# Opening and mixed stage in one block: zero fills, stores, row buffers and chunk positions rearranged

**Profiler page.** How to read it: one execution, slowest core, us unless ns; L and a number is a source line. 1 busy time by engine, 2 the same in 40 slices (tenths; PEclk the granted TensorE clock), 3 DMA queues, 4 the chain that set the end, 5 groups by cost and what they waited for, 6 DMA issues and landing times. The chain is left out here.

```text
span 3055.7 us, 51982 instructions; the slowest of 8 cores (3012.4 to 3055.7 us)
## 1 busy us (share of the span) xinstructions
PE 2509.2 (82%) x13834; PEld 1196.3 (39%) x13834; DVE 1520.3 (50%) x2932; ACT 902.8 (30%) x1968; POOL 365.8 (12%) x1032
## 2 busy tenths in 40 slices
PE   7245899999999988878764848878788869999998
PEld 7222445544554533323221324434344423334343
DVE  3421434423433435545442827767677776457543
ACT  2111234433433320000000435545455535303520
POOL 1120000000000000000000113323233210011001
PEclk9997899999999979888887969999899989999999
DMA  6485568765954678999999372252423364245332
GB/s 214 176 185 139 109 138 163 140 133 133 175 123 118 127 158 155 176 187 192 192 180 317 102 158 83 84 118 84 118 84 104 124 210 147 89 165 200 118 120 101
DMA packets 131583, 445.99 MB, mean 146 GB/s; under 512 B 16340, under 2 KB 22100, under 8 KB 110184
## 3 DMA queue, kind: packets, MB, share of 16 engines
q0 software_dynamic: 31312, 188.76, 33.2%
q1 hardware_dynamic: 96552, 241.31, 24.0%
q10 hardware_dynamic: 3456, 12.58, 1.3%
HBM read 530.42 MB, written 71.57 MB: 197 GB/s over the span
## 5 line engine op out<-in xcount | busy, mean ns | idle before, releaser
L510 PE MATMUL psum<-mix_w,mix_hr 128*128 x1472 | 388.3, 412 | 113.8 <-DMA mix_w<-w2l 63.9
L510 PE MATMUL psum<-mix_w,mix_xgT 128*128 x1472 | 357.9, 387 | 15.5 <-DMA mix_w<-w1l 15.3
L1073 DVE TENSOR_TENSOR mix_acc<-mix_acc,psum 128x512 f32<-128x512 f32 x322 | 221.5, 688 | 218.3 <-PE psum L510 217.3
L510 PEld LDWEIGHTS psum<-mix_w,mix_hr 128*128 128x128 bf16 x1472 | 148.0, 103 | 340.4 <-issue 246.6
L1014 DVE COPY mix_hst<-psum 128x512 bf16<-128x512 bf16 x184 | 78.1, 425 | 362.8 <-PE psum L851 362.1
L1692 PE MATMUL psum<-xn,l1ffn_wq 128*128 128x512 bf16 x1024 | 234.9, 383 | 9.7 <-DVE l1ffn_wq L1764 9.7
L1723 PE MATMUL psum<-l1ffn_wq,l1ffn_h_g 128*128 128x512 bf16 x1024 | 232.1, 380 | 0.4 <-DVE l1ffn_s1s L1837 0.2
L1156 ACT ACTIVATE mix_h<-psum 128x512 bf16<-128x512 f32 x184 | 109.9, 597 | 352.3 <-PE psum L880 346.0
L510 PEld LDWEIGHTS psum<-mix_w,mix_xgT 128*128 128x128 bf16 x1472 | 138.9, 99 | 156.5 <-issue 29.5
L1117 ACT ACTIVATE mix_P<-psum,mix_nm 128x384 bf16<-128x384 f32 (+2 forms) x256 | 141.8, 559 | 152.0 <-DVE mix_nm L982 113.9
L1764 DVE SCALAR_TENSOR_TENSOR l1ffn_wq<-l1ffn_wf,thr_s,l1ffn_lo 128x1024 bf16<-128x1024 f32 x128 | 164.5, 1285 | 13.7 <-DVE l1ffn_lo L1762 0.5
(11 more groups left out here) (238 smaller groups left out, 3863.1 us busy)
## 6 DMA issues: line engine op xcount, KB each, us to landing
mix_w<-w1l POOLq DMA_DIRECT2D x64, 1024.0 KB, 36.5
mix_w<-w2l POOLq DMA_DIRECT2D x64, 1024.0 KB, 23.7
l1ffn_wf<-wfl SPq DMA_DIRECT2D x64, 512.0 KB, 4.5
l1ffn_wf<-wpl SPq DMA_DIRECT2D x64, 512.0 KB, 3.5
mix_hr<-h_sc SPq DMA_DIRECT2D x88, 256.0 KB, 34.9
h_sc<-mix_hst SPq DMA_DIRECT2D x40, 512.0 KB, 2.6
mix_xg<-xnT_sc SPq DMA_DIRECT2D x16, 1024.0 KB, 17.9
l1attn_tab<-rot SPq DMA_DIRECT2D x64, 256.0 KB, 3.7
```

The lines of the kernel that those rows point to most:

```text
L510: it = self.e.matmul(out, lhsT, ap, **kw)
L1073: e.tensor_add(a, a, ps).then_inc(ve.sem, ve.mark(("acc", s, u)))
```

**Timings so far.**

| | before |
|---|---|
| time, median of 3 runs | 3068.58 us (3067.48 to 3196.51) |
| profiled execution, time | 3057.27 us |
| its slowest core, span | 3055.7 us |
| other cores, span | 3012.4 to 3053.4 us |
| granted TensorE clock, mean of the eight cores | 0.936 to 0.948 |
| busy: TensorE / VectorE / ScalarE / GpSimd | 82% / 50% / 30% / 12% |

**Computes.**

```python
x = L0_attn_x                                  # (8, 2048, 1024), one of the 8 per core
xn = _layernorm(x, axis=-1)
# layer 0: windowed attention, 16 heads of 64, blocks of 256, each query sees 256 keys back
Q, K, V = xn @ q_w.T + q_b, xn @ k_w.T + k_b, xn @ v_w.T + v_b
attn = softmax(mask(Q K^T / 8)) V @ o_w.T + o_b
# layer 0: mixture of 8 experts, 1024 -> 4096 -> 1024, top 1
logits = xn @ Wr + br
idx = jnp.argmax(logits, axis=-1)
gate = softmax(logits)[idx]
ffn = gate * (gelu(xn @ W1[idx] + b1[idx], approximate=False) @ W2[idx] + b2[idx])
x = x + attn + ffn
# layer 1: retention and a ternary feed-forward (1024 -> 4096 -> 1024), not touched
xn = _layernorm(x, axis=-1)
x = x + L1_attn(xn) + L1_ffn(xn)
```

**Modification.** Front and mix become one block, so each engine goes on to its mix program without waiting for the others. Buffers are placed so that both fit: x has 8 buffers instead of 4, the order of the w2 buffers and the first w1 buffer shift, and the normalized tokens lie elsewhere. The zero fills go from the sync queue, after all x loads, to GpSimd's queue, in three parts held back by the router matmuls. The first activation store goes between the x loads; the first two groups of transposed activations and the q, k and v weights are loaded within the opening, and w1 tiles 0 to 3 before the scatter, 4 to 7 behind it. The bias tiles load and split early. The gathered rows have four buffers. The chunks stand at steps 23, 39, ..., 103, 115 and 127. The output projection takes tiles 8 to 15 first.

```diff
-    xt = [st.at("x%d" % s, K.XRES + s * 4096, 1024, F32) for s in range(4)]
-    xTt = [st.at("xT%d" % s, K.XRES + 16384 + s * 4096, 1024, F32) for s in range(4)]
-    xg = [st.at("xg%d" % s, K.XRES + 32768 + s * 8192, 8 * 512) for s in range(2)]
-    xtok = K.xn
-    zero = st.buf("zero", 1024)
+    xt = [st.at("x%d" % s, K.XN + s * 4096, 1024, F32) for s in range(8)]
+    xTt = [st.at("xT%d" % s, K.POOL + 71680 + s * 4096, 1024, F32) for s in range(4)]
+    xtok = st.at("xtok", K.POOL, NT * 1024)
+    xg = [st.at("xg%d" % s, K.POOL + 32768 + s * 8192, 8 * 512) for s in range(2)]
+    bf2 = st.at("bf2", K.POOL + 49152, 1024, F32, 40)
+    zero = st.at("zero", K.POOL + 53248, 1024)
+    bf = st.at("bf", K.XRES + 49152, 4096, F32, 40)
+    brf = st.at("brf", K.XRES + 32768, 2048, F32)[64:97, :]
...
+        def store(g):
+            e.wait_ge(ve.sem, ve[("cp", 4 * g + 2)])
+            e.wait_ge(se.sem, se[("cp", 4 * g + 3)])
+            e.dma_start(K.xnT_sc[g], xg[g % 2]).then_inc(gst[g % 2].sem, gst[g % 2].mark(g))
+
         for name, dst in [("ident_bf", K.ident_bf), ("rcon", K.rcon), ("wrl", wr_s),
                           ("ones_f32", K.ones_f32)]:
             e.dma_start(dst, K.ins[name][:]).then_inc(cld.sem, cld.mark(name))
         for i in range(NT):
-            s = i % 4
-            if i >= 4:
-                e.wait_ge(se.sem, se[("xn", i - 4)])
-                e.wait_ge(ve.sem, ve[("bs", i - 4)])
+            s = i % 8
+            if i >= 8:
+                e.wait_ge(se.sem, se[("xn", i - 8)])
+                e.wait_ge(ve.sem, ve[("bs", i - 8)])
             e.dma_start(xt[s], K.x_in[i * 128:(i + 1) * 128, :]).then_inc(
                 xld[s].sem, xld[s].mark(i))
             if i >= 4:
                 e.wait_ge(pe.sem, pe[("lg", i - 4)])
-            e.dma_start(xTt[s], K.ins["xTl"][i]).then_inc(tld[s].sem, tld[s].mark(i))
+            e.dma_start(xTt[i % 4], K.ins["xTl"][i]).then_inc(tld[i % 4].sem, tld[i % 4].mark(i))
+            if i == 1:
+                for h in (0, 32):
+                    e.dma_start(bf[h:h + 8, :], K.ins["b1"][:]).then_inc(bld.sem, bld.mark(("b1", h)))
+                    e.dma_start(bf2[h:h + 8, :], K.ins["b2"][:]).then_inc(bld.sem, bld.mark(("b2", h)))
+                    e.dma_start(brf[h:h + 1, 0:1024], K.ins["v_b"][:]).then_inc(
+                        bld.sem, bld.mark(("vb", h)))
+                    e.dma_start(brf[h:h + 1, 1024:2048], K.ins["o_b"][:]).then_inc(
+                        bld.sem, bld.mark(("ob", h)))
+            if i == 13:
+                store(0)
         for name, dst in [("ones_bf", K.ones_bf), ("tri", tri), ("br_bc", br_s),
                           ("ident_f32", K.ident_f32), ("qkb", K.qkb),
                           ("lnw_lay", K.lnw), ("lnb_lay", K.lnb)]:
             e.dma_start(dst, K.ins[name][:]).then_inc(crt.sem, crt.mark(name))
-        e.wait_ge(po.sem, po["z"])
-        for h in (0, 32):
-            e.dma_start(bf[h:h + 8, :], K.ins["b1"][:]).then_inc(bld.sem, bld.mark(("b1", h)))
-            e.dma_start(bf2[h:h + 8, :], K.ins["b2"][:]).then_inc(bld.sem, bld.mark(("b2", h)))
-        for u in range(NU):
-            e.dma_start(K.xg_sc[u * 128:(u + 1) * 128, :], zero).then_inc(
-                zst.sem, zst.mark(u))
-        for g in range(4):
-            e.wait_ge(ve.sem, ve[("cp", 4 * g + 2)])
-            e.wait_ge(se.sem, se[("cp", 4 * g + 3)])
-            e.dma_start(K.xnT_sc[g], xg[g % 2]).then_inc(gst[g % 2].sem, gst[g % 2].mark(g))
+        store(1)
+        e.wait_ge(se.sem, se[("xn", 11)])
+        e.wait_ge(ve.sem, ve[("bs", 11)])
+        e.wait_ge(gst[0].sem, gst[0][0])
+        K.group(e, 0)
+        e.wait_ge(gst[1].sem, gst[1][1])
+        K.group(e, 1)
+        store(2)
+        store(3)
         e.wait_ge(gst[0].sem, gst[0][2])
         e.wait_ge(gst[1].sem, gst[1][3])
...
-        e.memset(K.b2hl, 0.0)
-        e.memset(bf, 0.0)
-        e.memset(bf2, 0.0).then_inc(po.sem, po.mark("z"))
+        e.memset(K.b2hl, 0.0).then_inc(po.sem, po.mark("z"))
+        e.wait_ge(po.sem, po["z"])
+        for u in range(NU):
+            if u % 8 == 0:
+                e.wait_ge(pe.sem, pe[("lg", 3 * u // 8 + 2)])
+            e.dma_start(K.xg_sc[u * 128:(u + 1) * 128, :], zero).then_inc(
+                zst.sem, zst.mark(u))
+        e.wait_ge(pe.sem, pe[("lg", 10)])
+        for n in "kqv":
+            e.dma_start(K.wqkv[n], K.ins[n + "wl"][0]).then_inc(K.qpre.sem, K.qpre.mark(n))
+        e.wait_ge(pe.sem, pe[("lg", 13)])
+        e.wait_ge(K.gld[0].sem, K.gld[0][0])
+        for m in range(4):
+            e.dma_start(K.w1t[m + 2], K.ins["w1l"][m]).then_inc(K.w1pre[0].sem, K.w1pre[0].mark(m))
         e.wait_ge(zst.sem, zst[NU - 1])
         e.wait_ge(ve.sem, ve["slot"])
         for i in range(NT):
@@ -305,7 +331,8 @@
                     ap=K.slot[:, i:i + 1], axis=0),
                 in_=xtok[:, i * 1024:(i + 1) * 1024], in_offset=None).then_inc(
                     scat.sem, scat.mark(i))
-        e.wait_ge(scat.sem, scat[NT - 1])
+        for m in range(4, 8):
+            e.dma_start(K.w1t[m + 2], K.ins["w1l"][m]).then_inc(K.w1pre[1].sem, K.w1pre[1].mark(m))
...
+    STEP = [16 * c + 23 for c in range(6)] + [115, NP - 1]
+    AFTER = {n: c for c, n in enumerate(STEP)}
+    ROWS = list(range(8, NT)) + list(range(8))
+    K.w1t, K.wqkv, K.gld = wt, w, gld
...
     def chunk_at(n):
-        return n // 16 if n % 16 == 7 else None
+        return AFTER.get(n)
+
+    def last_take(c):
+        done = [t for t in FIRST] + [t for n in range(STEP[c] + 1) for t in tasks(n)]
+        return [(owner(t), t) for t in done[-2:]]
+
+    def next_task(c):
+        return ORDER[len(FIRST) + sum(len(tasks(n)) for n in range(STEP[c] + 1))]
+
+    FOLLOWS = {next_task(c): c for c in range(8)}
+
+    def group(e, b):
+        if b < NB:
+            e.dma_start(xg[b % 2], K.xnT_sc[b % 4]).then_inc(gld[b % 2].sem, gld[b % 2].mark(b))
+
+    K.group = group
...
-        return (m + 8) % NW
+        return (m + 2) % NW
...
-        e.memset(brz, 0.0).then_inc(po.sem, po.mark("z"))
-        quarter(0)
-        for m in range(NW):
+        e.wait_ge(K.fse.sem, K.fse[("xn", NT - 1)])
+        for m in (8, 9):
             first(m)
         for c in range(8):
-            if c in (1, 3, 5):
-                e.wait_ge(pe.sem, pe[("q", 2 * c + 1, 1)])
-                quarter((c + 1) // 2)
+            if c in (0, 2, 4):
+                e.wait_ge(pe.sem, pe[("q", 2 * c + 3, 1)])
+                quarter(c // 2 + 1)
...
-                s = u % 2
-                if u >= 2:
-                    e.wait_ge(pe.sem, pe[("xt", u - 2)])
+                s = u % 4
+                if u >= 4:
+                    e.wait_ge(pe.sem, pe[("xt", u - 4)])
                 e.dma_start(xgr[s], K.xg_sc[u * 128:(u + 1) * 128, :]).then_inc(
                     rld[s].sem, rld[s].mark(u))
...
-        group(0)
         e.dma_start(edge, K.ins["edge"][:]).then_inc(eld.sem, eld.mark("edge"))
-        group(1)
-        units(0)
-        units(1)
         e.wait_ge(pe.sem, pe[("q", 0, 1)])
-        group(2)
+        group(e, 2)
         for b in range(NB):
             if b:
                 keep_attn(b - 1, 1)
+            c = chunk_at(8 * b + 3)
+            if c is not None:
+                keep_hidden(c)
...
+            if b == 1:
+                e.wait_ge(K.scat.sem, K.scat[NT - 1])
+                for u in range(4):
+                    units(u)
+            c = chunk_at(8 * b + 7)
+            if c is not None:
+                keep_hidden(c)
...
-                e.wait_ge(ald[kind].sem, ald[kind][b // 4])
-            if kind == "v" and x == 0 and b % 2 == 0 and b:
-                e.wait_ge(ve.sem, ve[("ht", (b - 2) // 2, NU - 1)])
+                if b // 4:
+                    e.wait_ge(ald[kind].sem, ald[kind][b // 4])
+                else:
+                    e.wait_ge(K.qpre.sem, K.qpre["v"])
+            if t in FOLLOWS:
+                e.wait_ge(ve.sem, ve[("ht", FOLLOWS[t], NU - 1)])
...
-            n0 = 16 * c + 7
+            n0 = STEP[c]
...
-        e.wait_ge(eld.sem, eld["edge"])
-        e.wait_ge(ve.sem, ve["brow"])
+        e.wait_ge(K.fse.sem, K.fse[("cp", NT - 1)])
         for t in FIRST:
             task(t)
+        e.wait_ge(K.fve.sem, K.fve["U1"])
+        R = UnitRegs(e, K.ei)
+        e.wait_ge(eld.sem, eld["edge"])
         scores(0)
...
+        def run(*programs):
+            te, vec, act, gp, sp = zip(*programs)
             with nc.Block() as block:
-                if te:
-                    block.tensor(te)
-                if vec:
-                    block.vector(vec)
-                if act:
-                    block.scalar(act)
-                if gp:
-                    block.gpsimd(gp)
-                if sp:
-                    block.sync(sp)
+                block.tensor(lambda e: [f(e) for f in te])
+                block.vector(lambda e: [f(e) for f in vec])
```

(11 more changed lines are left out.)

**Predicted.** Where the change acts first, TensorE was taken to wait on transfers, which also limit the second layer. The terms summed as 3069 - 55 - 28 + 24 = 3010 us, range 2970 to 3052.

**Outcome.** Change in run time: -2.6%.

The changed kernel takes 2989.14 us (median of 4 runs, 2984.52 to 3095.36), the one before 3068.03 us beside it on the same chip. The ratio is 0.9739 with a 95% interval of 0.9703 to 0.9776: 2.6% faster, about 80 us.

What follows compares the result with a forecast made beforehand.

Steps and rivals of the forecast that it cites:

- Term 1: Opening up to attention: x loads end near 103 us, routing 20 us later, attention near 135 us, 50 to 60 us earlier.
- Term 2: First expert chunk (chunk 0): its waits go, and part of its low clock, winning 25 to 35 us more.
- Term 3: Last chunks and second layer: later, closer chunks start the w2 stream about 28 us later; 20 to 28 us given back.
- The strongest way to the other side: Second layer loses 28 us in full, last chunk's 13 us wait adds, attention's clock falls; ends near 3075 us.

**Why the prediction was right, and where its terms were off.**

The forecast was 3010 us with a range of 2970 to 3052; the kernel took 2989.14 us. Side and range held, but 59 us were forecast and 79 us came, and two of the three terms were off.

**Main cause.** The gain lies ahead of the second expert chunk, and its largest single part is a buffer count. With two instead of four buffers for the gathered rows, all else of the change kept, the kernel took 3029.0 us, 36 us more; four buffers put into the old kernel alone brought 3068 us to 3041.26 us, 30 us less. With two buffers TensorE waited 26.5 us (six times up to 4.8 us) inside the first chunk (chunk 0), and the granted clock averaged 0.79 there against 1.00 after the change. The rest of the early gain is one of order: the first scores came at 167.1 us instead of 202.2 us, and w1 was there when chunk 0 asked for it.

**The clock.** In chunk 0 the same matmuls were busy for 78.87 us at a mean grant of 0.79, with 42 us of standstill among them, and for 64.88 us at 1.00 with hardly any. With the chunks put back at steps 7 to 119, TensorE stood for 21.2 us ahead of chunk 0 (until 210.4 us); the stretch in which it started again (206 to 213 us) was granted 0.50 (1.2 GHz), and from 220 us on it was 1.00. So a wait of TensorE cost more than its own length: 14 us of busy time on top of 42 us of waits. The Trainium skill, "TensorE: Matmul & The Clock Gate", Part 1, says that a gate lowers TensorE's clock to half after idleness; these rows agree.

**Term 1, attention 50 to 60 us earlier: its first projection came 67 us earlier, its scores only 35.** I had taken the first projection (189 us before) as the start of attention and put it near 135 us, 20 us of routing behind the end of the x loads. The last x tile was taken at 102.0 us and the first projection ran at 121.8 us, earlier than I thought. The step that failed is that the rest would move with it: from the first projection to the first scores, on which everything behind depends, it had been 13.1 us, and it became 45.3. TensorE stood three times in it. For 10.2 us it waited for VectorE, which had the routing until 135.9 us before it could take a projection's result; I had read when TensorE could begin and not which engine empties its banks. For 12.8 us it waited for ScalarE, but ScalarE and VectorE were themselves idle until 157.1 us, and no run tells why. And for 5.5 us it read the expert numbers into registers, which the kernel before had done while it stood at the boundary. On the four cores that did not have the second wait the scores came at 154 to 157 us, and these reads (143.9 to 153.9 us on core 5) were what stood before them. I had also charged the whole 65.3 us of TensorE's wait to the mask tile; 41.8 us of it were the block boundary, and 14.8 us the wait for the tile.

The opening itself hardly got shorter: routing was ready at 132.3 us, 134.6 before. What the early zero fills are worth alone no run shows.

**Term 2, 25 to 35 us in chunk 0: too small, it was 55** (120.7 to 65.6 us: 42 us of waits and 14 us of busy time at the low clock). The step that failed is the window: I had read the waits up to 300 us and found 12.5 us for rows, while the chunk ran until 349.6 us and waited 26.5 us. The two errors, 20 us too much and 27 us too little, nearly cancelled, which is luck. As measured on the two cores of the table the three terms add up to 67 us (35 + 55 - 23.5), and the cores differ by 72.0 us at the end.

**Term 3, 20 to 28 us given back by the late last chunks: right in size.** It was 23.5 us by the start of the second layer, of which 19.9 us are new waits for w1: the steps between the last chunks took 39 and 32 us, and I had worked out 43 us for the six loads that a chunk still needs. I had expected the loss mainly as less head start for w2; that wait did rise (63.9 to 80.0 us), but the wait for hidden rows fell (47.9 to 37.4 us), and the second layer took 515.4 us, 513.2 before (513.5 and 508.4 averaged over the eight cores).

**Were the later positions worth it?** No run shows a gain or a loss. With the chunks back at steps 7 to 119 and the rows asked for early the kernel took 2995.53 us (ratio 0.9757 against 0.9739, intervals overlapping). Chunk 0 then starts while the transfer engines are full (1.01 until 206 us) and stretches from 66 to 84 us; what the tail saves, the start pays. I had counted the w1 wait of chunk 0 (15.3 us) as won by the move; with the chunk at its old place it fell to 5.4 us all the same, since w1 was asked for earlier. The move is one of two ways that took the same time.

**The single block.** Split into two blocks, the changed kernel lost 53 us; with the eight w1 loads issued behind the boundary it lost 18 us (3007.92 us). At the block's end an instruction of GpSimd (DRAIN) ran for 47.2 us, until the w1 transfers issued inside had landed (191 us, 36 us after the last issue), and every engine waited for it; without them it ran for 14.5 us, until 3.4 us after the last issue, and the boundary opened at 156 us. So 18 us is what the missing boundary brings over a well-ordered pair of blocks, and the other 35 us is only what early loads would have cost inside one. That two-block kernel had its first scores at 176.8 us, 25.4 us ahead of the kernel before. 10.0 us of this is the boundary (155.6 against 165.6 us), most of it a faster scatter: GpSimd issued its 16 parts in 19.5 us, where it had needed 26.6 us before, with single issues of up to 4.3 us instead of 0.96 while VectorE split the bias tiles, which the change moves ahead. That is two things at the same time, not a test. The other 15.4 us come behind the boundary, where the projections' inputs were already loaded and no w1 loads stood ahead of small tiles (the mask tile had been waited for until 189 us).

**The strongest way to the other side** (3075 us: second layer 28 us later, and a falling clock in attention) did not come: the second layer absorbed the delay within 2 us (5 us averaged over the eight cores). The clock did fall at the start of attention (0.78 from 143 to 190 us, behind waits and stops), but steps 0 to 23 took 78.7 us, 78.1 before without the chunk among them, and from 190 to 312 us it was 1.00.

The three parts, row buffers 36 us, boundary 18 us and the rest of the order about 26 us, are differences of whole kernels and need not add exactly; their intervals leave about 13 us either way on the first and 15 us on the second. The last is the remainder of the 80 us, with the tail's 24 us already taken off. How much of it belongs to the early weights for q, k and v, to the earlier bias work or to the zero fills was not tried apart.

**What to carry to other kernels.**

When a group of units stalls at a regular beat with idle transfer engines, look at the queue that asks for its input: a request that stands behind a wait for an output comes late however fast the transfer is. Two more buffers were a small edit here and won 30 to 36 us. Read a stage's waits to its very end before sizing a term, and add the clock that the standstills cost. Before large loads are moved ahead of a block boundary, look at how long the DRAIN at its end runs: the boundary may wait for them. A wait that ends at a transfer can contain other things, here a boundary and register reads; look at what the engine's queue did in it before charging it to the transfer.

**What was not expected of the hardware.**

- A block's end waited for transfers that GpSimd had issued in it, though no line of the kernel waited for their semaphores: its DRAIN ran for 47.2 us, until 35.9 us after the last issue, when the share of the transfer engines had gone from 1.00 to 0.00. With the loads moved behind the boundary it ran for 14.5 us, until 3.4 us after the last issue.
- Reading 23 numbers into TensorE's registers took 8.6 us (158.2 to 166.8 us, median 0.31 us each), and the profile shows the idle time of TensorE behind them as "issue".
- A row tile of 256 KB lands in 3.6 us (median of the changed kernel between 100 and 350 us). In the kernel with the old chunk positions, asked for at 189.7 us under w1 traffic, the first held TensorE until 210.4 us, and the five of that stretch took 20.7 us to land (median). The Trainium skill, "DMA: Bandwidth & Descriptors", section "SWDGE vs HWDGE vs iDMA", says that GpSimd's and the other engines' transfers use different queues of the same transfer engines, served in turn. Sharing is what the row shows; being served in turn did not keep a small transfer short here.
- ScalarE started one 0.58 us copy 15.45 us late behind a releaser that the profile names only as "remote", and VectorE its next one 19.9 us late, while the transfer engines were at 1.02 (143 to 190 us). Both wait for TensorE's semaphore there, and the matmuls that raise it are shown as ended by 145.3 us. In all four kernels with opening and mixed stage in one block, cores 0 to 3 have such a delay and cores 4 to 7 have none; the kernel before and the two-block kernel with the late w1 loads have it on no core. What delays it no run tells.
